# Two local attention layers on one core: rotation on GpSimd alone, one key buffer a batch, mixed values by DMA, masks in 64x64 tiles, orders written out slot by slot

## Chip, cores, metric

The kernel runs on one core of a Trainium2 chip. The metric is the device time of one execution in microseconds, lower is better; several runs of a kernel give a median. Engines are named as in the profile: PE is TensorE, DVE is VectorE, ACT is ScalarE, POOL is GpSimd, SP is SyncE.

## What is computed

A global attention layer (4 sequences of 1024 tokens, width 128, 16 heads of 8) with modulated layer norms, then a block of two local attention layers, which this change is about. Of the reference, without reshapes:

```python
def shift_token(t):                       # the second half of the channels one token back
    t1, t2 = jnp.split(t, 2, axis=-1)
    return jnp.concatenate([t1, pad_one_token(t2)], axis=-1)

def rotary_xpos(q, k):                    # DIM_HEAD = 64
    q = q * cos * scale + rotate_half(q) * sin * scale
    k = k * cos / scale + rotate_half(k) * sin / scale

def local_attention(q, k, v):             # WINDOW = 64: own window and the one before
    sim = jnp.einsum('bhwid,bhwjd->bhwij', bq * 8.0, bk)
    sim = jnp.where((i < j) | (i > j + WINDOW) | (j == -1), -finfo.max, sim)
    return jnp.einsum('bhwij,bhwjd->bhwid', softmax(sim), bv)

def _layer(x, ...):                       # run twice, 8 heads, inner width 512
    q, k, v = jnp.split(shift_token(x) @ wqkv, 3, axis=-1)
    q, k = rotary_xpos(l2norm(q) * qs, l2norm(k) * ksc)
    x = x + local_attention(q, k, v) @ wo
    h = layernorm(shift_token(x)) * lg + lb
    a, g = jnp.split(h @ w1 + b1, 2, axis=-1)          # 341 hidden channels each
    return x + (a * gelu(g)) @ w2 + b2
```

All of it is float32 in the local layers, except the masks.

## The kernel before

The first 804 us (preparation, global attention, and a finishing stage of which lines 803 to 874 are a part) stay as they are. `transformer_phase` computes the local layers. Its unit of work is a **tile** of 128 tokens, that is two windows: 8 tiles a sequence, 4 sequences, 2 layers, so 64 tiles. Its feed-forward part works on **chunks** of 512 tokens (four tiles), 16 in all.

Every engine walks through **slots** in an order written out by hand, and only semaphores tie the engines together. Slot s starts tile s, and takes later steps of the tiles before it. The steps of a tile, with the lines of before:

- PE projects values (`ps_vo`, L1163) and queries and keys (`ps_qk`, L1214). ACT squares (L1342), DVE sums the squares (L1483) and clips them (L1487), ACT takes logarithm and exponential (L1297, L1301), DVE corrects the inverse root in three small steps (L1442 to L1447) and multiplies, which gives `unit` (L1452).
- The rotation: POOL computes `unit` times cosine (L1538, two instructions of 512 elements) and swapped halves times sine (`turn_sin`, L1545, four of 256); DVE adds the two (L1475, `turned`). PE turns the eight 128x128 blocks (L1151, "the turn"), ACT keeps them as `q_t` and `k_t` (L1291, L1292) and copies the last 64 keys into the next tile's buffer (L1317), for the next tile's window before.
- PE writes the masks into `ps_sim` (L1172, two bf16 matmuls of 128x128 on 512 columns) and adds the similarities (L1181, 16 matmuls on 64x64 tiles). DVE takes the row maximum (L1463) and subtracts it (L1467), ACT takes the exponential (L1349), PE turns the probabilities into `ps_turn` (L1193), ACT keeps them (L1324).
- PE weighs the values (L1228, L1230, 16 matmuls; the last matmul output goes into `ps_sim` again), DVE divides by the sum (L1494, L1499), PE turns the heads (L1205), ACT keeps them (L1334). The odd window of a tile takes its values from `v_aug`, the even one from `v_mix`, which holds the values with the halves exchanged. ACT writes both: one copy of 128 rows and two of 64 rows (L1310 to L1312). Both tensors have 8 places, one a tile of a sequence.

The steps of a chunk, once four tiles are through: PE's output projection (L1108, eight instructions), DVE adds the input (L1375, L1378), PE centres (L1113), ACT squares, PE takes the variance (L1118), ACT the inverse root (L1257, L1260), DVE four norm steps (L1395 to L1404: the first, third and fourth read two SBUF tensors, the second `ps_mid` and one SBUF tensor), ACT scales into `mid_h` (L1265). Then three gates (PE L1127, each copied by ACT L1273), two gelus on ACT with a table load ahead and behind (L1281 to L1283), three linear parts (PE L1136, DVE product L1411), the down projection (PE L1141) and DVE's residual (L1417). All of these matmuls use the one PSUM bank `ps_mid`, so each waits until the one before has been read. DVE's `shift` (L1433, two copies from SBUF to SBUF) makes the shifted input of a chunk.

In before, `position()` gives each chunk step a quarter of a slot: in a group of four slots the output projection, centring and variance stand in the first slot, the gates in the second (`mid_h` at its start, the third gate at its end) and the linear and down steps in the last two. `iterate` runs eight slots at a time; iterations 2 and 3, and 5 to 7 of nine, are hardware loops (`Fori`), the others are written out. DVE's add of the rotation stands behind the shifted similarities and ahead of the sum of squares of the next tile; ACT's `q_t` and `k_t` stand ahead of the logarithm.

## Time and profile before

| | |
|---|---|
| median of 3 runs | 1694.36 us (1692.63 to 1695.75) |
| the profiled execution | 1690.39 us, of which the span of the records 1688.6 us |
| mean granted TensorE clock | 0.943 of full speed |
| busy over the span | PE 1465.1 us, DVE 1298.1, ACT 1215.4, POOL 424.4 |
| local layers | from 804 us to the end |

A busy time counts an engine's instructions; the time between them is put down to whoever released the next one. PE's matmuls overlap, and the end of each is modelled, so on PE the distance from start to start says more than the duration. A row of the timeline gives the start, the duration of the merged instructions and their count, and in brackets the idle time before, with its releaser. The granted clock is what the chip let TensorE run at; 1.00 is 2.4 GHz and 0.50 is 1.2 GHz.

### The profile page before, as it was taken

What the parts mean: (1) busy time and instruction counts of PE and PEld (TensorE: products, weight loads), DVE (VectorE), ACT (ScalarE), POOL (GpSimd) and SP (SyncE); (2) the same over time, 40 slices, a digit from 0 to 9 for tenths busy, and PEclk for the clock granted to TensorE, in tenths of its full rate; (3) what the DMA queues carried; (4) which work ended last, traced back from release to release, by engine and by line L of the source; (5) the groups of instructions that cost most, each with busy time, mean ns of one, the idle gap of its engine ahead of it and who ended that gap; (6) DMA issues with size and microseconds to landing.
All of it is one profiled execution on the core that took longest, in us unless ns stands there. A gap on an engine that the chain in (4) does not pass through costs nothing. (4 is left out here: it accounts for less than half of the span.)

```text
span 1688.6 us, 30976 instructions
## 1 busy us (share of the span) xinstructions
PE 1465.1 (87%) x10846; PEld 612.5 (36%) x10846; DVE 1298.1 (77%) x1633; ACT 1215.4 (72%) x2149; POOL 424.4 (25%) x604
## 2 busy tenths in 40 slices
PE   6679999999899999966678999888999988989875
PEld 4212222222122222212345555455555544545542
DVE  4579999999899999906467887777878776877752
ACT  4428888888788888877457767777676776667742
POOL 3312000000000000002344344343443443334410
PEclk9859999999999999998789999999999999999996
DMA  3951111111111110012000000000000000000001
GB/s 113 277 162 33 33 33 33 33 33 33 33 33 33 36 36 14 20 42 71 1 1 1 1 2 1 1 0 0 1 2 1 1 2 2 1 2 1 1 13 37
DMA packets 37522, 49.55 MB, mean 29 GB/s; under 512 B 7779, under 2 KB 19213, under 8 KB 37261
## 3 DMA queue, kind: packets, MB, share of 16 engines
q1 hardware_dynamic: 37389, 47.74, 9.8%
q8 instruction: 89, 1.46, 0.4%
q14 instruction: 44, 0.36, 0.1%
HBM read 24.26 MB, written 23.07 MB: 28 GB/s over the span
## 5 line engine op out<-in xcount | busy, mean ns | idle before, releaser
L608 DVE TENSOR_REDUCE row_max<-ps_max 128x1 f32<-128x1024 f32 x512 | 603.0, 1219 | 40.1 <-PE ps_max L643 35.6
L580 ACT ACTIVATE probs<-ps_score 128x512 f32<-128x512 f32 x1024 | 528.8, 603 | 91.4 <-PE ps_score L670 91.2
L643 PE MATMUL ps_max<-k_stack,q_stack 48*128 48x512 bf16 x1024 | 352.5, 400 | 12.3 <-PEq L82 7.8
L670 PE MATMUL ps_score<-q_stack,k_stack 51*128 51x512 bf16 x1024 | 310.9, 386 | 36.3 <-ACT probs L580 24.7
L1538 POOL TENSOR_TENSOR turned<-unit,table 128x512 f32<-128x512 f32 x128 | 160.3, 1274 | 485.3 <-DVE unit L1452 485.3
L684 PE MATMUL ps_out<-probs,v_slots 128*16 128x512 f32 x2048 | 274.6, 603 | 0.0
L670 PEld LDWEIGHTS ps_score<-q_stack,k_stack 51*128 51x128 bf16 x1024 | 76.4, 94 | 365.7 <-ACT probs L580 320.0
L1475 DVE TENSOR_TENSOR turned<-turned,turn_sin 128x1024 f32<-128x1024 f32 x64 | 78.4, 1225 | 134.5 <-POOL turn_sin L1545 134.5
L1545 POOL TENSOR_TENSOR turn_sin<-unit,table 128x256 f32<-128x256 f32 x256 | 178.0, 730 | 0.0
L504 POOL TENSOR_TENSOR max_parts<-zeros,row_max 128x16 bf16<-128x16 f32 x32 | 7.4, 231 | 583.3 <-DVE row_max L608 583.3
L1214 PE MATMUL ps_qk<-wqkv,shifted 128*128 128x512 f32 x256 | 123.8, 607 | 4.2 <-DVE unit L1452 4.2
L643 PEld LDWEIGHTS ps_max<-k_stack,q_stack 48*128 48x128 bf16 x1024 | 75.1, 94 | 108.3 <-DVE row_max L608 97.4
L1151 PE MATMUL ps_turn<-identity,turned 128*128 128x128 f32 x512 | 79.9, 306 | 32.0 <-DVE turned L1475 24.9
L1228 PE MATMUL ps_sim<-v_mix,probs_t 128*64 128x65 f32 x1024 | 75.3, 227 | 31.3 <-ACT probs_t L1324 31.0
L1291 ACT ACTIVATE q_t<-ps_turn 128x512 f32<-128x512 f32 x64 | 37.9, 593 | 87.4 <-PE ps_turn L1151 86.9
L1228 PEld LDWEIGHTS ps_sim<-v_mix,probs_t 128*64 128x64 f32 x1024 | 66.1, 140 | 80.9 <-ACT probs_t L1324 44.5
L1342 ACT ACTIVATE f_squares<-ps_qk 128x1024 f32<-128x1024 f32 x64 | 65.7, 1026 | 40.2 <-PE ps_qk L1214 40.2
L1483 DVE TENSOR_REDUCE norms<-f_squares 128x16 f32<-128x1024 f32 x64 | 77.6, 1213 | 9.1 <-ACT f_squares L1342 8.6
L1463 DVE TENSOR_REDUCE top<-ps_sim 128x8 f32<-128x1024 f32 x64 | 77.9, 1217 | 6.8 <-PE ps_sim L1181 6.3
L1151 PEld LDWEIGHTS ps_turn<-identity,turned 128*128 128x128 f32 x512 | 62.8, 155 | 51.1 <-DVE turned L1475 42.0
L1324 ACT ACTIVATE probs_t<-ps_turn 128x1024 f32<-128x1024 f32 x64 | 65.7, 1026 | 21.2 <-PE ps_turn L1193 20.9
L1452 DVE TENSOR_TENSOR unit<-ps_qk,inv_norm 128x1024 f32<-128x1024 f32 x64 | 78.3, 1224 | 2.6
(162 smaller groups left out, 2238.0 us busy)
## 6 DMA issues: line engine op xcount, KB each, us to landing
part_rows<-qk_parts SPq DMA_DIRECT2D x48, 256.0 KB, 6.4
head_rows<-head_out SPq DMA_DIRECT2D x32, 256.0 KB, 2.1
q_stack<-part_rows SPq DMA_DIRECT2D x32, 192.0 KB, 3.6
k_stack<-part_rows SPq DMA_DIRECT2D x32, 192.0 KB, 4.3
x_tok<-in_L_attn_x_dram SPq DMA_DIRECT2D x8, 256.0 KB, 3.2
q_stack<-max_rows SPq DMA_DIRECT2D x128, 3.0 KB
numer<-head_rows SPq DMA_DIRECT2D x4, 512.0 KB, 5.0
denom<-head_rows SPq DMA_DIRECT2D x4, 512.0 KB, 6.5
```

The source lines that it names most:

```text
L580: nc.scalar.activation(probs[:, n % RING, h], ps_score[slot % BANKS][:, :], ACT.Exp, scale=ATT_SCALE).then_inc(bank_read, 1)
L608: nc.vector.tensor_reduce(row_max[:, c, q, h:h + 1], ps_max[k % 2][:, :, :].rearrange("p a k -> p (a k)"), AX.X, ALU.max).then_inc(max_tak ...
L643: mm = nc.tensor.matmul(ps_max[k % 2][:, half, :], t["q_stack"][rows, 2 * j + pair, q * P:(q + 1) * P], t["k_stack"][rows, 2 * j + pair, h ...
L670: nc.tensor.matmul(ps_score[slot % BANKS][:, :], t["k_stack"][rows, 2 * j + pair, k * P:(k + 1) * P], t["q_stack"][rows, 2 * j + pair, c * ...
L684: mm = nc.tensor.matmul(ps_out[32 * h:32 * h + VW, :], t["v_slots"][:, j, k, h, :], probs[:, n % RING, h], start=(k == 0), stop=(k == KT - 1))
L1151: mm = nc.tensor.transpose(ps_turn[:, k * P:(k + 1) * P], turned[:, i % 2, k * P:(k + 1) * P], t["identity"][:, :])
L1214: mm = nc.tensor.matmul(ps_qk[:, w * INNER:(w + 1) * INNER], own, wqkv[:, tile_layer, w * INNER:(w + 1) * INNER], start=True, stop=True)
L1228: nc.tensor.matmul(out[0:64], probs_t[:, i % 2, h, 0:64], v_mix[:, i, h, :], start=True, stop=True)
L1452: nc.vector.tensor_tensor(unit[:, i % 2, :].rearrange("p (h d) -> p h d", d=LD), ps_qk[:, :].rearrange("p (h d) -> p h d", d=LD), guess.re ...
L1475: nc.vector.tensor_tensor(turned[:, i % 2, :], turned[:, i % 2, :], turn_sin[:, :], ALU.add).then_inc(rotated, 1)
L1538: nc.gpsimd.tensor_tensor(a_out[:, w], x[:, w], tab(0)[:, w].broadcast_to((P, LH, LD)), ALU.mult).then_inc(rope_step, 1)
L1545: nc.gpsimd.tensor_tensor(b_out[:, w, :, d:d + LD // 2], x[:, w, :, e:e + LD // 2], tab(1)[:, w, :, d:d + LD // 2].broadcast_to((P, LH, LD ...
```

## The change

Everything stands in `transformer_phase` and in the mask constant.

- **Rotation.** POOL does all of it: the cosine product as one instruction of 1024 elements, the two halves of the sine product with 512 each, and the add. DVE's add is gone.
- **Keys.** `k_t` holds the 1024 keys of a sequence behind 64 zero columns, in one buffer. A window reads 128 columns at its place, so ACT's copy of 64 keys is gone, and the order of the two halves in the similarities is "before, own" for both windows. ACT keeps `k_t` first and `q_t` second.
- **Values.** ACT writes `v_aug` only. SP copies its two halves, exchanged, into `v_mix` by two DMAs a tile. Both tensors have 5 places now, used in turn, and PE waits for the DMAs of the tile and of the one before.
- **Masks.** 64x128 constants, written by four bf16 matmuls on 64x64 tiles.
- **Heads.** One DVE multiply of 512 elements instead of two of 256.
- **Orders.** No loops: every engine's list of slots is written out, with functions named after the steps. The places of the chunk steps are other ones. With s the slot, in groups of four: "variance slot" (centring, variance), "gates slot" (norm steps, `mid_h`, all three gates), "gelu slot" (first two linear parts, gelus), "down slot" (third linear part, down projection, output projection of the next chunk, `shift`). The turn is PE's last attention step of a slot, and a tile is turned one slot after its projection instead of two.

The diff, cut to its core:

```diff
+V_RING = 5
-        k_t = sb("k_t", [P, 2, 4, P + WINDOW])
-        v_aug = sb("v_aug", [P, TPB, LH, LD + 1])
-        v_mix = sb("v_mix", [P, TPB, LH, LD + 1])
+        k_t = sb("k_t", [P, 4, WINDOW + N])
+        v_aug = sb("v_aug", [P, V_RING, LH, LD + 1])
+        v_mix = sb("v_mix", [P, V_RING, LH, LD + 1])
...
         def _(sp):
+            for n in range(TILES):
+                i, ahead = n % V_RING, (n + 1) % V_RING
+                sp.wait_ge(v_kept, n + 1)
+                after(sp, values_done, n + 2 - V_RING)
+                after(sp, v_mixed[n % 2], 32 * (n // 2))
+                for dst, src in ((v_mix[0:64, ahead], v_aug[64:P, i]), (v_mix[64:P, i], v_aug[0:64, i])):
+                    sp.dma_start(dst, src).then_inc(v_mixed[n % 2], 16)
...
-                mask = masks[:, 0 if i == 0 else 1, :]
-                for bank in range(2):
-                    nc.tensor.matmul(ps_sim[:, bank, :], t["identity_bf"][:, :],
-                                     mask.rearrange("p (a k) -> p a k", a=1).broadcast_to((P, 4, P)),
-                                     start=True, stop=False, skip_group_check=True)
+                for win in range(2):
+                    for bank in range(2):
+                        at = slice(64 * bank, 64 * bank + 64)
+                        mask = masks[at, 1 if i == 0 and win == 0 else 0, :]
+                        nc.tensor.matmul(ps_sim[64 * win:64 * win + 64, bank, :], t["identity_bf"][at, at],
+                                         mask.rearrange("p (a k) -> p a k", a=1).broadcast_to((64, 4, P)),
+                                         start=True, stop=False, skip_group_check=True)
...
-                nc.scalar.activation(v_mix[0:64, i, :, 0:LD], src[0:64], ACT.Copy)
-                nc.scalar.activation(v_mix[64:P, (i + 1) % TPB, :, 0:LD], src[64:P], ACT.Copy).then_inc(v_kept, 1)
-                nc.scalar.activation(k_t[:, (i + 1) % 2, :, P:], k_t[:, i % 2, :, WINDOW:P], ACT.Copy)
+                nc.scalar.activation(k_t[:, :, WINDOW + P * i:WINDOW + P * (i + 1)], src[:, 1], ACT.Copy)
+                nc.scalar.activation(q_t[:, n % 2], src[:, 0], ACT.Copy).then_inc(turn_kept, 1)
...
-                after(dve, rope_step, 6 * n + 6)
-                nc.vector.tensor_tensor(turned[:, i % 2, :], turned[:, i % 2, :], turn_sin[:, :], ALU.add
-                                        ).then_inc(rotated, 1)
+                nc.gpsimd.tensor_tensor(a_out, x, cos.broadcast_to((P, 2, LH, LD)), ALU.mult).then_inc(rope_step, 1)
+                after(pool, rotated, n)
+                for half in range(2):
+                    d, e = half * LD // 2, (1 - half) * LD // 2
+                    nc.gpsimd.tensor_tensor(b_out[:, :, :, d:d + LD // 2], x[:, :, :, e:e + LD // 2],
+                                            sin[:, :, :, d:d + LD // 2].broadcast_to((P, 2, LH, LD // 2)),
+                                            ALU.mult).then_inc(rope_step, 1)
+                pool.wait_ge(rope_step, 3 * n + 3)
+                nc.gpsimd.tensor_tensor(turned[:, n % 2, :], turned[:, n % 2, :], turn_sin[:, :], ALU.add
+                                        ).then_inc(rotated, 1)
```

The order on ACT, which the diff shows whole only in its new form (s is the slot, the second argument how many slots the step comes after its tile or its chunk's first tile):

```python
for s in SLOTS:
    keep_v(tile(s, 0));           gelu(chunk(s, 10))
    keep_probs(tile(s, 3));       square_mid(chunk(s, 8));   scale_mid(chunk(s, 9))
    square_qk(tile(s, 0));        keep_gate(chunk(s, 9), 0); keep_gate(chunk(s, 9), 1)
    keep_heads(tile(s, 4));       exponentials(tile(s, 2));  invert_norms(tile(s, 0))
    keep_gate(chunk(s, 9), 2);    keep_qk(tile(s, 1));       root_mid(chunk(s, 8))
```

What moves on DVE around the four norm steps (`mid_h`, `mid_h`, `mid_sq`, `mid_c`; `unit` starts the rotation on POOL). Before, in the slot of the variance and gates:

```order
L1494 RECIPROCAL inv_sum<-ps_sim 128x8
L1499 TENSOR_TENSOR heads<-ps_sim,inv_sum 128x256 x2
L1395 SCALAR_TENSOR_TENSOR mid_h<-mid_sq 128x512
L1398 SCALAR_TENSOR_TENSOR mid_h<-ps_mid,mid_h 128x512
L1401 SCALAR_TENSOR_TENSOR mid_sq<-mid_h,mid_sq 128x512
L1404 TENSOR_TENSOR mid_c<-mid_c,mid_sq 128x512
L1442 SCALAR_TENSOR_TENSOR norms<-inv_norm 128x16
L1445 TENSOR_TENSOR norms<-norms,clipped 128x16
L1447 SCALAR_TENSOR_TENSOR inv_norm<-norms,inv_norm 128x16
L1452 TENSOR_TENSOR unit<-ps_qk,inv_norm 128x1024
L1463 TENSOR_REDUCE top<-ps_sim 128x8
```

Now, at the start of the gates slot:

```order
L1383 SCALAR_TENSOR_TENSOR norms<-inv_norm 128x16
L1386 TENSOR_TENSOR norms<-norms,clipped 128x16
L1388 SCALAR_TENSOR_TENSOR inv_norm<-norms,inv_norm 128x16
L1393 TENSOR_TENSOR unit<-ps_qk,inv_norm 128x1024
L1444 SCALAR_TENSOR_TENSOR mid_h<-mid_sq 128x512
L1447 SCALAR_TENSOR_TENSOR mid_h<-ps_mid,mid_h 128x512
L1450 SCALAR_TENSOR_TENSOR mid_sq<-mid_h,mid_sq 128x512
L1453 TENSOR_TENSOR mid_c<-mid_c,mid_sq 128x512
L1402 TENSOR_REDUCE top<-ps_sim 128x8
L1406 TENSOR_TENSOR f_probs<-ps_sim,top 128x1024
```

The norm steps stood behind the division of the heads and ahead of the inverse norms and `unit`; now they stand behind `unit` and ahead of the next tile's row maximum.

On DVE around `shift` (`shifted`). Before, in the fourth slot of a group:

```order
L1494 RECIPROCAL inv_sum<-ps_sim 128x8
L1499 TENSOR_TENSOR heads<-ps_sim,inv_sum 128x256 x2
L1433 COPY shifted<-xa 64x512 x2
L1442 SCALAR_TENSOR_TENSOR norms<-inv_norm 128x16
L1445 TENSOR_TENSOR norms<-norms,clipped 128x16
L1447 SCALAR_TENSOR_TENSOR inv_norm<-norms,inv_norm 128x16
L1452 TENSOR_TENSOR unit<-ps_qk,inv_norm 128x1024
L1375 TENSOR_TENSOR x_mid<-ps_mid,xa 64x512
```

Now, in the down slot:

```order
L1388 SCALAR_TENSOR_TENSOR inv_norm<-norms,inv_norm 128x16
L1393 TENSOR_TENSOR unit<-ps_qk,inv_norm 128x1024
L1459 SCALAR_TENSOR_TENSOR hidden<-ps_mid,b,hidden 128x512
L1459 SCALAR_TENSOR_TENSOR hidden<-ps_mid,b,hidden 85x512
L1368 COPY shifted<-xa 64x512 x2
L1402 TENSOR_REDUCE top<-ps_sim 128x8
L1406 TENSOR_TENSOR f_probs<-ps_sim,top 128x1024
```

The copies stood ahead of `unit`; now they stand behind the `unit` of the slot before and ahead of the row maximum.

On PE around the gates (`ps_mid<-mid_h,w`; `ps_sim<-v_mix,probs_t` is the first of the 16 matmuls that weigh the values). Before:

```order
L1172 MATMUL ps_sim<-masks,identity_bf 128x512 x2
L1181 MATMUL ps_sim<-k_t,q_t 64x128 x16
L1193 MATMUL ps_turn<-identity,f_probs 128x128 x8
L1127 MATMUL ps_mid<-mid_h,w 128x512
L1205 MATMUL ps_vo<-identity,heads 128x128 x4
L1214 MATMUL ps_qk<-wqkv,shifted 128x512 x2
L1127 MATMUL ps_mid<-mid_h,w 128x512
L1228 MATMUL ps_sim<-v_mix,probs_t 64x65
```

Now, in the gates slot:

```order
L1159 MATMUL ps_mid<-mid_sq,mean 128x512
L1067 MATMUL ps_vo<-wqkv,shifted 128x512
L1112 MATMUL ps_turn<-identity,f_probs 128x128 x8
L1093 MATMUL ps_sim<-masks,identity_bf 64x512 x4
L1100 MATMUL ps_sim<-k_t,q_t 64x128 x16
L1073 MATMUL ps_qk<-wqkv,shifted 128x512 x2
L1138 MATMUL ps_vo<-identity,heads 128x128 x4
L1168 MATMUL ps_mid<-mid_h,w 128x512 x2
L1168 MATMUL ps_mid<-mid_h,w 85x512
L1126 MATMUL ps_sim<-v_mix,probs_t 64x65
```

Two gates stood between attention steps and the third behind the weighing; now the three stand together ahead of the weighing.

## Rows read from the trace of the kernel before

**Rows 1.** busy times of one stretch: us and instruction counts of PE, PEld, DVE, ACT, POOL, then PEclk, DMA:

```profile
804.00:1689.00 885.00, 760.70 (x6400) 435.35 (x6400) 632.63 (x1014) 588.26 (x953) 335.38 (x384) 0.94 0.01 3
```

**Rows 2.** line 1452 over the whole span (min/median/max ns), and its eighth start:

```profile
L1452 DVE TENSOR_TENSOR unit<-ps_qk,inv_norm x64: 1223/1224/1226, 814.6 to 1607.3; 128x1024 f32<-128x1024 f32 x64
...
895.87 1.23 DVE L1452 TENSOR_TENSOR unit<-ps_qk,inv_norm 128x1024 f32<-128x1024 f32 x1
```

**Rows 3.** timeline of a tile (start, us; idle before and who ended it), DVE, POOL, ACT:

```profile
1210.24 1.22 DVE L1452 TENSOR_TENSOR unit<-ps_qk,inv_norm 128x1024 f32<-128x1024 f32 x1
...
1211.55 2.50 POOL L1538 TENSOR_TENSOR turned<-unit,table 128x512 f32<-128x512 f32 x2 [8.11 <-DVE unit L1452]
1214.00 2.79 POOL L1545 TENSOR_TENSOR turn_sin<-unit,table 128x256 f32<-128x256 f32 x4
...
1216.82 1.23 DVE L1475 TENSOR_TENSOR turned<-turned,turn_sin 128x1024 f32<-128x1024 f32 x1 [2.96 <-POOL turn_sin L1545]
...
1219.23 0.60 ACT L1291 ACTIVATE q_t<-ps_turn 128x512 f32<-128x512 f32 x1 [0.94 <-PE ps_turn L1151]
...
1221.42 1.23 DVE L1452 TENSOR_TENSOR unit<-ps_qk,inv_norm 128x1024 f32<-128x1024 f32 x1
```

**Rows 4.** timeline of the finishing stage, DVE and POOL; line 874 over the span:

```profile
763.67 0.68 DVE L861 TENSOR_TENSOR inv_step<-denom,inverse 128x512 f32<-128x512 f32 x1
763.83 1.64 POOL L803 TENSOR_TENSOR context<-numer,inverse 128x512 f32<-128x512 f32 x1 [10.06 <-DVE inverse L864]
764.39 1.63 DVE L864 SCALAR_TENSOR_TENSOR inverse<-inv_step,inverse 128x512 f32<-128x512 f32 x1
...
776.46 1.27 POOL L803 TENSOR_TENSOR context<-numer,inverse 128x512 f32<-128x512 f32 x1 [4.07 <-DVE inverse L864]
...
777.02 1.00 DVE L874 TENSOR_SCALAR xa<-c_normed,mod 128x512 f32<-128x512 f32 x1
...
L874 DVE TENSOR_SCALAR xa<-c_normed,mod x8: 546/994/998, 777.0 to 802.8; 128x512 f32<-128x512 f32 x8
```

**Rows 5.** stretch 1395 to 1400 us, columns as in rows 1:

```profile
1395.00:1400.00 5.00, 3.97 (x11) 2.54 (x12) 1.70 (x6) 1.50 (x4) 0.00 (x0) 0.50 0.03 7
```

**Rows 6.** timeline of PE in two stretches:

```profile
1228.03 0.27 PE L1228 MATMUL ps_sim<-v_mix,probs_t 128*64 128x65 f32 x1 [1.94 <-ACT probs_t L1324]
...
1229.25 1.09 PE L1151 MATMUL ps_turn<-identity,turned 128*128 128x128 f32 x8
...
1237.88 2.74 PE L1141 MATMUL ps_mid<-hidden,w 128*128 128x512 f32 x6
...
1242.57 3.60 PE L1108 MATMUL ps_mid<-heads_t,wout 128*128 128x512 f32 x8
...
1395.12 1.97 PE L1151 MATMUL ps_turn<-identity,turned 128*128 128x128 f32 x8 [3.35 <-issue]
1398.00 5.09 PE L1108 MATMUL ps_mid<-heads_t,wout 128*128 128x512 f32 x8 [0.91 <-issue]
```

**Rows 7.** groups by line, 860 to 1600 us (total us, mean ns), POOL:

```profile
L1545 POOL TENSOR_TENSOR turn_sin<-unit,table 128x256 f32<-128x256 f32 x235 | 163.5, 731 | 0.0
L1538 POOL TENSOR_TENSOR turned<-unit,table 128x512 f32<-128x512 f32 x118 | 147.8, 1275 | 435.4 <-DVE unit L1452 435.4
```

**Rows 8.** timeline of ACT around the two gelus:

```profile
1222.77 1.28 ACT L1281 ACT_TABLE_LOAD   x1
...
1226.96 1.02 ACT L1324 ACTIVATE probs_t<-ps_turn 128x1024 f32<-128x1024 f32 x1
```

**Rows 9.** groups by line, 860 to 1600 us, ACT and DVE; one gate in PE's timeline:

```profile
L1273 ACT ACTIVATE hidden<-ps_mid,b 128x512 f32<-128x512 f32 (+1 forms) x42 | 28.7, 683 | 5.8 <-PE ps_mid L1127 5.8
...
L1265 ACT ACTIVATE mid_h<-mid_c,ln_b,ln_g 128x512 f32<-128x512 f32 x14 | 11.4, 813 | 26.4 <-DVE mid_c L1404 26.4
...
L1404 DVE TENSOR_TENSOR mid_c<-mid_c,mid_sq 128x512 f32<-128x512 f32 x14 | 9.7, 692 | 0.5
...
1210.60 1.13 PE L1127 MATMUL ps_mid<-mid_h,w 128*128 128x512 f32 x2 [0.43 <-ACT mid_h L1265]
```

796 lines of the change are left out of this document (388 added, 408 removed).

## Prediction

> **What bounds the kernel now.** I read the stretch table first, then the timelines of four tiles, then single rows. The local attention layers fill the last 885 us of the span, and TensorE, VectorE and ScalarE are busy for 761, 633 and 588 of them [rows 1]: no engine is full, so the orders and the waits set the pace. 64 tiles pass one behind the other; their `unit` multiplies start from 814.6 to 1607.3 us, 12.6 us a tile [rows 2]. Behind the start of the last one lie 1688.6 - 1607.3 = 81.3 us.
>
> A fast tile takes 11.18 us from one `unit` to the next (1210.24 to 1221.42), and the timeline gives its chain [rows 3]: `unit` 1.22, GpSimd's products 2.50 and 2.79, then VectorE's add, for which VectorE had stood still for 2.96 us, TensorE's turn, ScalarE's q_t (1219.23) and k_t, logarithm and exponential, three small VectorE steps, `unit`. ScalarE works in written order: the exponential of tile n+1 stands behind q_t and k_t of tile n. In the other tiles the feed-forward steps of a chunk stand in the same orders.
>
> Two more things are to be seen. First, **VectorE and GpSimd stop each other** in some pairs. In the finishing stage a product on GpSimd (763.83) began while VectorE worked on two SBUF inputs (763.67, 0.68 long) and took 1.64, where 1.27 is usual. The next VectorE operation, again with two SBUF inputs (764.39), took 1.63, and ended 0.55 after GpSimd. The scaling of `xa`, with one SBUF source (777.02), took 1.00 and ended 0.29 after GpSimd's product (776.46 + 1.27); its shortest was 0.546 [rows 4]. In the local layers GpSimd now works only beside VectorE operations that read PSUM, and the add waits for it. Second, **TensorE's clock**: after a stop of 3.35 us the granted clock was 0.50, which is 1.2 of 2.4 GHz, the turn took 1.97 instead of 1.09 and the output projection 5.09 instead of 3.60; after a stop of 1.94 the turn was 1.09 [rows 5, 6].
>
> **The change part by part.** *Rotation on GpSimd.* One product over 1024 elements, two over 512, one add over 1024. GpSimd took 1.275 for 512 and 0.731 for 256 elements [rows 7], that is 0.19 and 0.00213 an element. My estimates are 2.4 + 1.3 + 1.3 + 2.4, with self-waits 7.5 us; 7.3 to 8.0. VectorE loses the add of 1.23 and the wait ahead of it.
>
> *Value and key copies.* ScalarE loses two copies and a short one a tile; they lie beside the path in the slots that bind below. The DMAs in their place have three slots, some 30 us, until the values are weighed, and SP has nothing else to do then: nothing.
>
> *Masks.* Two matmuls of 512 columns become four on 64x64 tiles. I take 0.3 us for them; 0.2 if four run together, 0.9 if one after the other (0.43 is the spacing of 512 columns: 3.60 for eight instructions, less a tail of 0.16 [rows 6]). They are on the path twice a group, so the ends are -0.2 and +1.2 a group.
>
> By the Trainium skill (TensorEngine Tiling (Array Packing), Key Properties) tiles work in parallel and a change of the tiling mode drains the engine, so masks in the similarity's own mode would be at the lower end. No row shows masks in that form; the sum doesn't rest on it.
>
> *Tiles without a chunk.* The new ScalarE order puts the exponential ahead of q_t and k_t. What binds then is a loop over two slots: rotation 7.5, turn 1.1, k_t and q_t 1.1, turned probabilities with masks and similarity 2.3, projection 1.9, squares 1.05, sums and clip 1.45, logarithm and exponential 0.6, small steps and `unit` 1.85, hand-overs 0.4. That is 19.3, or 9.7 a tile. The first seven intervals took 895.87 - 814.6 = 81.3 us [rows 2]; seven of 9.7 are 68: **-13 us**, from -9 to -15.
>
> *Groups of four tiles with a chunk.* Fourteen follow, 1607.3 - 895.9 = 711.4 us or 50.8 each, the stops at loop ends (3.35, [rows 6]) included. In the new order I follow the path from the turn at the end of one slot to that of the next. TensorE's own spacings are 0.93 for a turn (1.09 less the tail), 0.86 for one matmul of 512 columns, 1.72 for two, 1.34 for masks and similarity, 0.44 for the heads, 1.15 for the weighing (1228.03 to 1229.25, rounded down for the first, cold one).
> - Gates slot: turn and kept keys 2.2; the root of the variance, two ScalarE steps, 1.35; four norm steps 2.9 (0.69 each); `mid_h` 0.81; all three gates now stand together ahead of the weighing, and each waits for the copy of the one before, 1.13 + 0.68 + 1.13 + 0.68 + 0.97; weighing 1.15; hand-overs 0.3. Sum 13.3 [rows 9].
> - Gelu slot: turn, kept keys and values 2.6; both gelus with two table loads 4.19 (1222.77 to 1226.96 [rows 8]); behind them in ScalarE's order the kept probabilities 0.92 and the squares 1.03; sums and clip 1.4; first hidden product 0.74; its linear step 0.97; weighing 1.15. Sum 13.0.
> - Down slot, TensorE alone: turn and values 1.79, 0.5 until the keys are kept, probabilities 0.93, masks and similarity 1.34, linear 0.86, projection 1.72, down 2.58, heads 0.44, weighing 1.15. Sum 11.3.
> - Variance slot: turn 0.93, out 3.44, values 0.86, probabilities 0.93, masks and similarity 1.34, centring 0.86, projection 1.72, heads 0.44, weighing 1.15. Sum 11.7.
>
> That is 49.3; where the exponential comes late 49.7; I take 49.5. By itself the new order gains 1.3 us a group.
>
> *The stops.* The norm steps now stand directly behind `unit` in VectorE's order, and `unit` is what starts the rotation. Before, they stood ahead of `unit`, while GpSimd was idle. Three of the four have two SBUF inputs. By rows 4, whoever begins first finishes, the other follows with 0.55 (a norm step) or 1.15 (a half product) left. In the gates slot `unit` ends 3.3 us after the turn and the root 0.2 later: the first norm step waits for the long product until 5.75, the third for a half product, the fourth for the other, and the last ends at 9.8 instead of 6.4: **+3.4 on the path**. In the gelu slot the clip meets the end of the rotation, +0.4 (0 if so small an operation isn't held). In the down slot the two `shift` copies, of one source as the scaling of `xa`, meet two half products and hold up the shifted similarities, for which the weighing waits: +0.8. The variance slot waits for the late rotation: +0.2. From 49.5 that is 54.3; the later turn takes 0.3 from the gates slot: 54.0.
>
> The Trainium skill (SBUF — State Buffer, § SBUF: two separate sides) has this as a rule: one pair of ports is lent to VectorE or GpSimd for a whole instruction, and a VectorE operation with two SBUF inputs or in a two-port mode needs it. By that rule the trace agrees (1.63 for an operation of 0.69).
>
> *The clock.* TensorE has 7.2 us of work between the turn and the gates (0.93 + 0.86 + 0.86 + 0.93 + 1.34 + 1.72 + 0.44, tail 0.16), and `mid_h` comes at 10.7: a stop of 3.5. In the gelu slot it stops for 3.1 to 3.5, behind the gelus. 3.35 dropped the clock, 1.94 did not [rows 6]. One drop makes two or three instructions 0.7 to 0.9 longer. I take 1.8 at 0.6, twice a group: **+2.2**, from 0 to 4.8.
>
> *After the last tile* the steps of chunks 14 and 15 follow each other as before, and no rotation runs beside their norm steps: 0, from -2 to +3.
>
> **Sum.** 14 x (54.0 + 2.2) = 786.8, less 2 because the first group lacks linear and down steps, is 785; minus 711.4 it is +73; with -13, **+60 us**. On the profiled execution's 1690.4 that is 1750; on the median of 1694.4, 0.2% above it, 1754. I put down **1752**.
>
> **Rivals.** *No stops*, the case on the other side, faster. The norm steps and copies pass beside the rotation undisturbed. For it: the pairs of rows 4 are few, and lie in another stage. Against it: all of them were held, in three kinds of pair. A group is 49.5, with one drop of the clock at most: 14 x 49.5 - 2 - 711.4 = -20, with -13 it is -33: 1661. The sign turns at 51.9 a group, that is if stops and clock cost under 2.4 of the 6.7 that I put on them.
>
> *Stops, but the clock stays high.* The gaps are near the length at which it fell. 54.0 a group gives +43 - 13 = +30: 1724. If the root ends before the rotation begins, 0.2 us apart in my working, the first norm step goes first, 0.9 less a group: 1712.
>
> *GpSimd keeps VectorE out for its four operations in a row.* In rows 4 it had one operation at a time, so they show only that GpSimd gets in between two of VectorE's. The gates slot gains 3.7, the down slot 2.6: 60.3 a group, 1812, and 1843 with the clock.
>
> *The mixed values come late*, so that the DMAs don't do their work in time: a landing would have to take over 25 us. I give it no chance worth a number.
>
> **How the numbers follow.** Stops and clock drops (1735 to 1780) 0.44; stops with a high clock (1700 to 1735) 0.19; no stops, or a third of them (1640 to 1690) 0.22; about level 0.05; ports held through (1790 to 1850) 0.10. The range leaves out the far half of the last and a few of the fastest: 1662 to 1805. A measurement of this kernel tells about 0.2%, or 3.4 us, from no change: faster 0.22, same 0.05, slower 0.73.
>
> **What would show it.** GpSimd's operations at 2.4, 1.3, 1.3 and 2.4 us. The first, third and fourth norm step at 1.5 to 2.7 us instead of 0.69, and still 0.69 for the second, which reads PSUM; `shift` copies longer than before; GpSimd's own operations longer at the same places. First tiles under 10 us from `unit` to `unit`, gates slots of 16 to 18. Turns or gates at half speed behind TensorE stops of over 3 us. Wrong, if the norm steps stay at 0.69: then it is 1661. Wrong also, if a path binds that I hold for slack: the weighing behind the shifted similarities in the gates slot, or the masks.

## The result: 1810 us, slower by 7 per cent, and the profile after

The changed kernel took 1810.46 us (median of 4 runs, 1810.08 to 1816.43) against 1693.49 beside it: ratio 1.0705, 95% interval 1.0687 to 1.0722. That is 117 us more, where 60 were forecast; 1810 lies just above the range (1662 to 1805). The direction was right, the size was not.

The stretch of the local layers, to be read against [rows 1] (busy us and counts of PE, PEld, DVE, ACT, POOL, then PEclk and DMA):

```profile
804.00:1809.00 1005.00, 801.60 (x6526) 457.81 (x6525) 635.03 (x878) 500.22 (x760) 477.63 (x256) 0.88 0.09 20
```

Up to 804 us nothing changed. The stretch is 120 us longer, TensorE's busy time is 41 us longer, and its granted clock here went from 0.94 to 0.88. From the 64 starts of `unit` the 120 us come out: the first start is 3.8 us earlier (810.74 for 814.58), the first seven intervals take 70.0 us for 81.3, the fourteen groups of four 846.7 for 711.4, and what lies behind the last start 81.0 for 81.3. So -3.8 - 11.3 + 135.3 - 0.3 = +119.9, the difference of the spans (119.8). **All of the loss is in the groups of four: 60.5 us each for 50.8.**

The gates slot of one group, from `unit` to `unit` (start, duration, idle time before and who ended it):

```profile
1198.91 1.23 DVE L1393 TENSOR_TENSOR unit<-ps_qk,inv_norm 128x1024 f32<-128x1024 f32 x1
...
1200.21 2.36 POOL L1528 TENSOR_TENSOR turned<-unit,table 128x1024 f32<-128x1024 f32 x1 [4.70 <-DVE unit L1393]
...
1200.37 2.75 DVE L1444 SCALAR_TENSOR_TENSOR mid_h<-mid_sq 128x512 f32<-128x512 f32 x1 [0.24 <-ACT mid_sq L1292]
...
1202.54 3.38 POOL L1532 TENSOR_TENSOR turn_sin<-unit,table 128x512 f32<-128x512 f32 x2
...
1203.16 0.69 DVE L1447 SCALAR_TENSOR_TENSOR mid_h<-ps_mid,mid_h 128x512 f32<-128x512 f32 x1
...
1203.88 0.92 DVE L1450 SCALAR_TENSOR_TENSOR mid_sq<-mid_h,mid_sq 128x512 f32<-128x512 f32 x1
1204.84 1.63 DVE L1453 TENSOR_TENSOR mid_c<-mid_c,mid_sq 128x512 f32<-128x512 f32 x1
1205.99 2.68 POOL L1536 TENSOR_TENSOR turned<-turned,turn_sin 128x1024 f32<-128x1024 f32 x1
...
1207.37 1.13 PE L1168 MATMUL ps_mid<-mid_h,w 128*128 128x512 f32 x2 [3.50 <-ACT mid_h L1298]
...
1209.27 2.08 PE L1168 MATMUL ps_mid<-mid_h,w 128*128 128x512 f32 x2 [0.78 <-ACT hidden L1306]
...
1212.12 2.00 PE L1168 MATMUL ps_mid<-mid_h,w 128*85 128x512 f32 x2 [0.78 <-ACT hidden L1306]
...
1217.58 1.23 DVE L1393 TENSOR_TENSOR unit<-ps_qk,inv_norm 128x1024 f32<-128x1024 f32 x1
```

(Lines left out between rows are marked by dots.) The first norm step starts 0.16 us behind GpSimd's long product and ends 0.55 behind that product's end: 2.75 us for 0.69. The second reads `ps_mid` and isn't held. The third ends behind the first half product, the fourth behind the second, and GpSimd's second half product and its add lose time to them as well (3.38 for two halves, usually 2.5; 2.68 for 2.36). TensorE stands still for 3.50 us; its first gate is at full speed, and the second and third are at half, 2.08 and 2.00 for 1.13 and 1.09. The second and third are so in all fourteen groups; the first gate is at full speed in seven and at half in seven, whose gates slots take 19.3 us or more where this one takes 18.7. The four norm steps over the whole span, and the copies of the layer whose input is `xb` (min/median/max ns):

```profile
L1444 DVE SCALAR_TENSOR_TENSOR mid_h<-mid_sq x16: 692/2748/2881, 895.0 to 1776.5; 128x512 f32<-128x512 f32 x16
...
L1447 DVE SCALAR_TENSOR_TENSOR mid_h<-ps_mid,mid_h x16: 691/691/692, 897.8 to 1777.3; 128x512 f32<-128x512 f32 x16
...
L1450 DVE SCALAR_TENSOR_TENSOR mid_sq<-mid_h,mid_sq x16: 691/918/924, 898.6 to 1778.0; 128x512 f32<-128x512 f32 x16
...
L1453 DVE TENSOR_TENSOR mid_c<-mid_c,mid_sq x16: 693/1626/1631, 899.5 to 1778.7; 128x512 f32<-128x512 f32 x16
...
L1368 DVE COPY shifted<-xb x16: 407/1087/2483, 1238.2 to 1662.3; 64x512 f32<-64x512 f32 x16
```

GpSimd's own operations, by line (total us, mean ns):

```profile
L1532 POOL TENSOR_TENSOR turn_sin<-unit,table 128x512 f32<-128x512 f32 x128 | 173.0, 1373 | 0.0
L1536 POOL TENSOR_TENSOR turned<-turned,turn_sin 128x1024 f32<-128x1024 f32 x64 | 156.0, 2438 | 5.0
L1528 POOL TENSOR_TENSOR turned<-unit,table 128x1024 f32<-128x1024 f32 x64 | 151.4, 2365 | 463.9 <-DVE unit L1393 463.9
```

Then the end of the gelu slot and the down slot of the same group:

```profile
1227.05 2.08 PE L1177 MATMUL ps_mid<-mid_h,w 128*128 128x512 f32 x2 [3.18 <-DVE hidden L1459]
...
1230.98 1.97 PE L1081 MATMUL ps_turn<-identity,turned 128*128 128x128 f32 x8
...
1232.57 1.22 DVE L1393 TENSOR_TENSOR unit<-ps_qk,inv_norm 128x1024 f32<-128x1024 f32 x1
...
1233.87 2.38 POOL L1528 TENSOR_TENSOR turned<-unit,table 128x1024 f32<-128x1024 f32 x1 [7.73 <-DVE unit L1393]
...
1236.20 2.50 POOL L1532 TENSOR_TENSOR turn_sin<-unit,table 128x512 f32<-128x512 f32 x2
...
1237.56 0.75 DVE L1459 SCALAR_TENSOR_TENSOR hidden<-ps_mid,b,hidden 85x512 f32<-85x512 f32 x1 [3.11 <-PE ps_mid L1177]
...
1238.23 3.24 DVE L1368 COPY shifted<-xb 64x512 f32<-64x512 f32 x2
...
1238.77 2.41 POOL L1536 TENSOR_TENSOR turned<-turned,turn_sin 128x1024 f32<-128x1024 f32 x1
...
1241.50 1.23 DVE L1402 TENSOR_REDUCE top<-ps_sim 128x8 f32<-128x1024 f32 x1
```

Behind a stop of 3.18 us the second linear part and the turn run at half clock. The turn therefore ends 0.88 later, everything behind it on TensorE too, the third hidden product starts 4.99 us behind `unit`, and the two `shift` copies then meet GpSimd's second half product and its long add: the second copy waits for an add of 2.41 us. They take 3.24 us instead of 0.84, ahead of the row maximum on which the weighing depends. Late by 0.88, and the copies fall into a worse place by another 1.4 (with the turn in time they take 1.82): the price of the clock does not end where the clock comes back. Ten of the fourteen down slots are so, at 15.7 us; in the others with copies it is 13.4.

### The profile page after: what moved, and what is told of

Its sections match the earlier page's. It is cut to its first block and busy times, and to the rows that moved or that the text cites. A ratio compares the mean times of both kernels' runs of the same rounds, so it can differ in the third digit from the quotient of the medians.

```text
span 1808.4 us, 30523 instructions
## 1 busy us (share of the span) xinstructions
PE 1507.6 (83%) x10974; PEld 636.9 (35%) x10974; DVE 1302.1 (72%) x1505; ACT 1128.5 (62%) x1957; POOL 566.8 (31%) x476
## 3 DMA queue, kind: packets, MB, share of 16 engines
q1 hardware_dynamic: 47629, 64.78, 13.2%
q8 instruction: 92, 1.51, 0.3%
## 5 line engine op out<-in xcount | busy, mean ns | idle before, releaser
L1528 POOL TENSOR_TENSOR turned<-unit,table 128x1024 f32<-128x1024 f32 x64 | 151.4, 2365 | 463.9 <-DVE unit L1393 463.9
L1532 POOL TENSOR_TENSOR turn_sin<-unit,table 128x512 f32<-128x512 f32 x128 | 173.0, 1373 | 0.0
L1168 PE MATMUL ps_mid<-mid_h,w 128*128 128x512 f32 (+1 forms) x96 | 90.8, 1046 | 80.7 <-ACT mid_h L1298 55.8
L1536 POOL TENSOR_TENSOR turned<-turned,turn_sin 128x1024 f32<-128x1024 f32 x64 | 156.0, 2438 | 5.0
L1414 DVE RECIPROCAL inv_sum<-ps_sim 128x8 f32<-128x8 f32 x64 | 13.2, 206 | 150.5 <-PE ps_sim L1128 150.0
L1126 PE MATMUL ps_sim<-v_mix,probs_t 128*64 128x65 f32 x1024 | 92.8, 258 | 24.6 <-DVE f_probs L1406 24.4
L1262 ACT ACTIVATE k_t<-ps_turn 128x512 f32<-128x512 f32 x64 | 38.0, 593 | 117.9 <-PE ps_turn L1081 117.7
L1126 PEld LDWEIGHTS ps_sim<-v_mix,probs_t 128*64 128x64 f32 x1024 | 83.6, 170 | 74.9 <-issue 73.8
L1177 PE MATMUL ps_mid<-mid_h,w 128*128 128x512 f32 (+1 forms) x96 | 63.7, 751 | 49.8 <-DVE hidden L1459 49.8
L1128 PE MATMUL ps_sim<-v_aug,probs_t 128*64 128x65 f32 x1024 | 93.3, 259 | 0.0
```

Of the source, the lines that this page charges most:

```text
L1126: nc.tensor.matmul(out[0:64], probs_t[:, n % 2, h, 0:64], v_mix[:, i, h, :], start=True, stop=True)
L1128: mm = nc.tensor.matmul(out[64:P], probs_t[:, n % 2, h, 64:P], v_aug[:, i, h, :], start=True, stop=True)
L1168: nc.tensor.matmul(ps_mid[0:width, :], w1[:, place(c)[0], HID + at:HID + at + width], mid_h[:, :], start=True, stop=True).then_inc(gate_do ...
L1528: nc.gpsimd.tensor_tensor(a_out, x, cos.broadcast_to((P, 2, LH, LD)), ALU.mult).then_inc(rope_step, 1)
L1532: nc.gpsimd.tensor_tensor(b_out[:, :, :, d:d + LD // 2], x[:, :, :, e:e + LD // 2], sin[:, :, :, d:d + LD // 2].broadcast_to((P, 2, LH, LD ...
L1536: nc.gpsimd.tensor_tensor(turned[:, n % 2, :], turned[:, n % 2, :], turn_sin[:, :], ALU.add).then_inc(rotated, 1)
```

## The experiments

All times below are medians beside runs of the kernel before in the same series (1690.5 to 1693.5 us). The mean length of each slot, from the starts of `unit` in the profiled execution (14 groups; the slot is named by the chunk step in it, from the `unit` ahead of it to its own):

| kernel | variance | gates | gelu | down | group | us |
|---|---|---|---|---|---|---|
| before (other slots) | – | – | – | – | 50.8 | 1693.5 |
| after | 12.0 | 19.0 | 14.6 | 14.9 | 60.5 | 1810.5 |
| norm steps over `ps_mid` | 12.0 | 12.7 | 13.3 | 13.2 | 51.3 | 1687.9 |
| copies one slot earlier | 12.5 | 19.2 | 16.2 | 11.9 | 59.7 | 1803.6 |
| both | 12.5 | 12.7 | 15.6 | 12.0 | 52.8 | 1710.7 |
| add back on VectorE | 12.2 | 19.4 | 15.2 | 14.5 | 61.4 | 1828.8 |
| filler matmuls in the stops | 12.0 | 16.5 | 13.2 | 13.2 | 55.0 | 1736.3 |
| hidden product first | 12.0 | 18.5 | 10.9 | 13.2 | 54.7 | 1737.6 |
| `ps_mid`, copies two slots earlier | 12.5 | 12.7 | 14.3 | 12.0 | 51.5 | 1689.1 |
| the same, filler in the gelu slot | 12.5 | 12.7 | 13.2 | 11.5 | 49.9 | 1669.4 |
| `ps_mid`, copies, hidden product first | 12.5 | 12.7 | 10.9 | 11.5 | 47.6 | 1635.8 |
| the same, add on VectorE | 12.2 | 12.8 | 11.0 | 12.6 | 48.5 | 1651.2 |
| the same without it, gates spread | 12.5 | 11.5 | 11.2 | 11.5 | 46.7 | 1625.6 |

Theory at the start: the held norm steps and copies, and the clock that falls in the stops of TensorE which they make. Rival: the new order itself sets the pace, and what is held lies beside it.

**Norm steps that read PSUM.** The same four steps, with the results in between written into `ps_mid`, so that each has one PSUM input (stt and tt stand for `scalar_tensor_tensor` and `tensor_tensor`):

```diff
-    stt(out=mid_h,  in0=mid_sq, scalar=-0.5, in1=mid_sq, mult, mult)
-    stt(out=mid_h,  in0=ps_mid, scalar=EPS,  in1=mid_h,  add,  mult)
-    stt(out=mid_sq, in0=mid_h,  scalar=1.5,  in1=mid_sq, add,  mult)
-    tt(mid_c, mid_c, mid_sq, mult)
+    stt(out=ps_mid, in0=ps_mid, scalar=EPS,  in1=mid_sq, add,  mult)
+    stt(out=ps_mid, in0=ps_mid, scalar=-0.5, in1=mid_sq, mult, mult)
+    stt(out=ps_mid, in0=ps_mid, scalar=1.5,  in1=mid_sq, add,  mult)
+    tt(mid_c, ps_mid, mid_c, mult)
```

> The changed kernel, with its four norm steps written so that each reads ps_mid and one SBUF tensor (the intermediate results go into ps_mid), same values up to rounding. Theory (stops by the shared SBUF side, and the clock that falls in the stop of TensorE that they make): the four steps take 2.8 to 3.1 us together instead of 6.1, TensorE's stop ahead of the gates shrinks from 3.5 to under 1, the gates are at 1.13 instead of 2.08; gates slot 18.7 to about 14.2, 14 groups x 4.5 = 63 us less: 1747 us (1735 to 1765). If only the stops count and the clock falls all the same: 14 x 3.2 = 45 less, 1765. Rival (the new order paces the slot, the held steps lie beside the path): 1800 to 1812.

1687.85 us, ratio 0.9989 (0.9959 to 1.0019): not 63 but 123 us less. The whole loss is gone, and with it the rival. The timeline of a gates slot (`unit` started at 1204.22), and the linear part of the gelu slot:

```profile
1205.68 0.70 DVE L1444 SCALAR_TENSOR_TENSOR ps_mid<-ps_mid,mid_sq 128x512 f32<-128x512 f32 x1 [0.24 <-ACT mid_sq L1292]
...
1206.41 0.70 DVE L1447 SCALAR_TENSOR_TENSOR ps_mid<-ps_mid,mid_sq 128x512 f32<-128x512 f32 x1
...
1207.15 0.70 DVE L1450 SCALAR_TENSOR_TENSOR ps_mid<-ps_mid,mid_sq 128x512 f32<-128x512 f32 x1
...
1207.88 0.69 DVE L1453 TENSOR_TENSOR mid_c<-ps_mid,mid_c 128x512 f32<-128x512 f32 x1
...
1209.47 1.13 PE L1168 MATMUL ps_mid<-mid_h,w 128*128 128x512 f32 x2 [0.29 <-ACT mid_h L1298]
...
1211.38 1.13 PE L1168 MATMUL ps_mid<-mid_h,w 128*128 128x512 f32 x2 [0.78 <-ACT hidden L1306]
...
1213.28 1.09 PE L1168 MATMUL ps_mid<-mid_h,w 128*85 128x512 f32 x2 [0.78 <-ACT hidden L1306]
...
1226.41 1.12 PE L1177 MATMUL ps_mid<-mid_h,w 128*128 128x512 f32 x2 [3.18 <-DVE hidden L1459]
```

0.70 us each, with the same rotation beside them; TensorE's stop is 0.29 us and all gates are at full speed. The gates slot lost 6.3 us, of which the steps themselves are 3.2 (2.75 + 0.69 + 0.92 + 1.63 against 2.79) and the rest the clock. I had priced one slow gate; and two things in other slots weren't in my sum: behind the same stop of 3.18 us the linear part now ran at full speed in thirteen of the fourteen groups (1.12 for 2.08), and with the turn in time the copies took 1.82 instead of 3.24.

**Copies one slot earlier**, in the gelu slot ahead of the first hidden product (on VectorE):

```diff
-                if chunk(s, -1) is not None:      # behind the third hidden product
-                    shift(chunk(s, -1))
+                if chunk(s, -2) is not None:      # ahead of gated_hidden(chunk(s, 10), 0)
+                    shift(chunk(s, -2))
```

> The changed kernel, with the two shift copies one slot earlier on VectorE (gelu slot, ahead of the first hidden product, where VectorE waits and GpSimd has ended). Theory (in the down slot the copies are held by the rotation and hold up the shifted similarities, for which the weighing waits): copies at 0.4 us each, down slot 15.7 to about 13 us, 14 x 2.7 = 38 less: 1772 us (1760 to 1782). Rival (the copies only fill time in which VectorE would wait for the similarities): down slot 15.2 or more, 1800 to 1812.

1803.58, ratio 1.0654 (1.0628 to 1.0680): 7 us less, neither 38 nor nothing. The copies are at 0.42 us each and the down slot lost 3.0; but the gelu slot gained 1.6 and the variance slot 0.5. I had taken VectorE for idle there. It isn't: in after the first hidden product follows the clip with no idle time (both gelus were finished before), so the copies stood on the path, and made TensorE's stop longer (4.06 us in a group, for 3.18). The clock now fell in all fourteen gelu slots, for eleven. Why the variance slot is longer is not shown.

**Both** edits:

> Both edits together (norm steps over ps_mid, shift copies early). Theory: the two stops stand in different slots, so the savings add: 1810 - 63 - 38 = 1709 us (1690 to 1735), what is left of the loss against 1693 being the clock in the gelu slot. Rival (one path behind the other takes over): the sum of both savings is reached by less than two thirds, over 1743.

1710.69, ratio 1.0113 (1.0089 to 1.0138). The number of the theory came out, but not by its sum: the norm steps gave 123, and the copies in that place took 23 back (gelu slot 15.6 for 13.3). Only 0.85 us of that slot's 2.3 are the copies themselves: TensorE's stop is 4.05 us for 3.18 in the thirteen groups that have them, and the linear part behind it took 1.92 to 2.08 us there, for 1.12. A total that fits is no proof of its terms; the table of slots is what told them apart.

**The add back on VectorE**, three products left on GpSimd:

```diff
-                nc.gpsimd.tensor_tensor(turned[:, n % 2, :], turned[:, n % 2, :], turn_sin[:, :], ALU.add)   # rope
+                if tile(s, 1) is not None:        # on VectorE, ahead of sum_norms
+                    add_turned(tile(s, 1))
```

> The changed kernel, with the rotation's add back on VectorE (between the shifted similarities and the sum of squares, as before), three products left on GpSimd (5.0 us of 7.4). Theory (any GpSimd work behind unit holds the norm steps, the add is not needed for it): the norm steps still take 5 to 6 us, the shift copies meet less; first tiles 11 instead of 10 us; 1790 to 1815. Rival (the length of the rotation on GpSimd is the cause): under 1750.

1828.76, ratio 1.0803 (1.0779 to 1.0827): slower than after. GpSimd works 5.1 us a tile instead of 7.5, and the norm steps still take 2.49, 0.69, 0.89 and 1.51 us (means), 5.6 together. So the amount of work on GpSimd is not the cause; that there is any behind `unit`, beside operations with two SBUF inputs, is.

**The clock by itself.** Held steps and copies stay; two matmuls that compute nothing needed fill the stops:

```diff
                 turn_heads(tile(s, 4))
+                if chunk(s, 9) is not None or chunk(s, 10) is not None:
+                    pe.wait_ge(probs_kept, min(s - 2, TILES))
+                    for _ in range(2):
+                        nc.tensor.matmul(ps_turn[:, 0:INNER], t["identity"][:, :], wqkv[:, 0, 0:INNER], ...)
```

> The changed kernel with its held norm steps and shift copies, and two added matmuls of 512 columns (identity times weights, into ps_turn, which is free there and is overwritten later) on TensorE behind the turned heads in the gates slot and in the gelu slot, where TensorE stood still for 3.5 and 3.18 us; they cost 1.7 us of that idle time and nothing else. It measures the clock's share by itself. Theory (the held steps cost 3.2 us in the gates slot, the rest of the loss is the clock that falls in the stops): gates, values and turn at full speed, gates slot 19.0 to about 16.3, gelu slot 14.6 to 13.2, down slot 14.9 to 13.4, a group 60.5 to 54.9, 14 x 5.6 = 78 less: 1732 us (1720 to 1750). Rival (the clock follows something else than TensorE's stops, or its drop lies beside the path): 1800 or more, with the granted clock at 0.88 in the local layers as now.

1736.29, ratio 1.0253 (1.0223 to 1.0282). **Adding work took 74 us away.** The norm steps are as long as in after, the gates are not:

```profile
1167.84 2.75 DVE L1449 SCALAR_TENSOR_TENSOR mid_h<-mid_sq 128x512 f32<-128x512 f32 x1 [0.24 <-ACT mid_sq L1297]
...
1170.62 0.69 DVE L1452 SCALAR_TENSOR_TENSOR mid_h<-ps_mid,mid_h 128x512 f32<-128x512 f32 x1
...
1171.34 0.92 DVE L1455 SCALAR_TENSOR_TENSOR mid_sq<-mid_h,mid_sq 128x512 f32<-128x512 f32 x1
...
1172.30 1.64 DVE L1458 TENSOR_TENSOR mid_c<-mid_c,mid_sq 128x512 f32<-128x512 f32 x1
...
1174.84 1.13 PE L1168 MATMUL ps_mid<-mid_h,w 128*128 128x512 f32 x2 [1.79 <-ACT mid_h L1303]
...
1176.74 1.13 PE L1168 MATMUL ps_mid<-mid_h,w 128*128 128x512 f32 x2 [0.78 <-ACT hidden L1311]
...
1178.65 1.09 PE L1168 MATMUL ps_mid<-mid_h,w 128*85 128x512 f32 x2 [0.78 <-ACT hidden L1311]
```

A group is 54.4 us in nine of fourteen and 55.0 on average, for 60.5; in three the clock fell all the same (56.9 to 58.5). The down slot lost 1.6 with it, though nothing was edited there: turn in time, copies at 1.82. This is the clock's share, 5.5 us a group. What is left to the norm-step version, 16.0 to 12.75 in the gates slot, is the held steps: 3.2.

**The first hidden product ahead of the sum of squares**, alone on after (VectorE, gelu slot):

```diff
+                if chunk(s, 10) is not None:
+                    gated_hidden(chunk(s, 10), 0)
                 if tile(s, 0) is not None:
                     sum_norms(tile(s, 0))
-                if chunk(s, 10) is not None:
-                    gated_hidden(chunk(s, 10), 0)
```

> The changed kernel, norm steps and shift copies held as they are; only the first hidden product stands ahead of the sum of squares on VectorE in the gelu slot. Theory (two separate prices: TensorE's stop in the gelu slot shrinks from 3.2 to about 1 us, so the clock stays there, and what the slow clock there does to the down slot goes too): gelu slot 14.6 to 10.9, down slot 14.9 to 13.4 or less, gates slot 19.0 unchanged; group 60.5 to 55.2, 14 x 5.3 = 74 less: 1736 us (1722 to 1755). Rival (the gelu slot's length and the down slot's are separate things, the shift copies stay held for 3.2 us whatever the clock): down slot 14.9 or more, over 1757.

1737.57, ratio 1.0286 (1.0266 to 1.0305). The gelu slot went to 10.9 us, the down slot to 13.2 with its copies at 1.82. The gates slot kept its held steps and its slow gates; it is 18.5 for 19.0, since the first gate is at full speed in all but one group. The prices of the two slots are separate in the main, and what the slow clock of the gelu slot does to the down slot goes with it.

**The add in the order of before.**

```diff
-                nc.vector.tensor_tensor(turned[:, i % 2, :], turned[:, i % 2, :], turn_sin[:, :], ALU.add)   # L1475
+                nc.gpsimd.tensor_tensor(turned[:, i % 2, :], turned[:, i % 2, :], turn_sin[:, :], ALU.add)   # behind L1545
```

> The kernel before, with only the rotation's add moved from VectorE to GpSimd (its orders, copies and masks unchanged; GpSimd's work a tile grows from 5.3 to about 7.7 us). There the norm steps stand ahead of unit, when GpSimd has nothing to do. Theory (the norm steps' place behind unit is the cause, not the rotation on GpSimd as such): norm steps stay at 0.69 us; the turn comes about 1 us later in the tiles in which the rotation is on the path: 1700 to 1750 us. Rival (a long rotation on GpSimd holds VectorE whatever the order): norm steps and copies of VectorE over 1.5 us, over 1780.

1745.51, ratio 1.0310 (1.0293 to 1.0327). By line, over the local layers (total us, mean ns), and one clip in the timeline:

```profile
L1485 DVE TENSOR_SCALAR clipped<-norms 128x16 f32<-128x16 f32 x64 | 48.7, 760 | 2.2
...
L1404 DVE TENSOR_TENSOR mid_c<-mid_c,mid_sq 128x512 f32<-128x512 f32 x16 | 11.1, 692 | 0.5
...
1086.21 2.27 DVE L1485 TENSOR_SCALAR clipped<-norms 128x16 f32<-128x16 f32 x1
```

The norm steps are at 0.69 beside a rotation of 7.8 us on GpSimd: there they stand ahead of `unit`. The loss is spread over the tiles, 12.3 us for 11.2 in the fast ones. There the clip, a step of 16 elements which takes 0.17 in every group of before, takes 2.27 to 2.29 in all fourteen groups; in the one shown it starts 0.10 us behind GpSimd's add, and the division of the heads follows it with no idle time. So this order has a stop of its own; how much of the 53 us is that and how much the longer rotation was not told apart. The two copies are at 0.42 each here in the groups.

**Copies two slots earlier**, in the gates slot behind the sum of squares, with the norm steps over `ps_mid`:

```diff
-                if chunk(s, -1) is not None:      # behind the third hidden product
-                    shift(chunk(s, -1))
+                if chunk(s, -3) is not None:      # behind sum_norms(tile(s, 0))
+                    shift(chunk(s, -3))
```

> The version over ps_mid for the norm steps (1688 us), with the two shift copies two slots earlier, in the gates slot behind the sum of squares, where VectorE waits 2.7 us for the weighed values and the rotation ends. Theory: copies off every path; down slot 13.4 to 11.6 as with the copies one slot earlier, gelu slot stays at 13.2 since nothing is added there, group 51.2 to 49.4, 14 x 1.8 = 25 less: 1663 us (1655 to 1672). Rival (the gelu slot lengthened in the version with the copies one slot earlier because of something that the early shift does to the projections, not because the copies stood in VectorE's order there): gelu slot over 14.5 us again, 1690 or more.

1689.09, ratio 0.9970 (0.9959 to 0.9982), where 1663 was expected. The copies are at 0.42 us and on no path, the down slot is down to 12.0, but the gelu slot takes 14.3. Its second linear part:

```profile
1231.19 1.88 PE L1177 MATMUL ps_mid<-mid_h,w 128*128 128x512 f32 x2 [3.18 <-DVE hidden L1459]
```

The stop is 3.18 us as in the norm-step version, and this time the clock fell, in all fourteen gelu slots. The slow work isn't the same in each: where the linear part was at 1.12 (five groups), the turn behind it was slow:

```profile
976.90 1.97 PE L1081 MATMUL ps_turn<-identity,turned 128*128 128x128 f32 x8
```

The rival (something in the projections) and the clock are told apart by the filler, in the gelu slot only (the same four lines as above, under `if chunk(s, 10) is not None`):

> The version with the norm steps over ps_mid and the copies in the gates slot (1689 us, its gelu slots at 14.3 us with the linear step at half clock behind a stop of 3.18 us), with two added matmuls of 512 columns into ps_turn in that stop. Theory (only the clock kept that version from the 1663 us that was expected of it): linear step at 1.12 instead of 1.88, gelu slot 14.3 to 13.2, group 51.5 to 49.9, 14 x 1.6 = 22 less: 1667 us (1660 to 1674). Rival (the longer gelu slot has another cause): 1682 or more.

1669.38, ratio 0.9882 (0.9865 to 0.9899): 20 us less by two useless matmuls, and the linear part is back at 1.12:

```profile
1163.72 1.98 PE L1220 MATMUL ps_turn<-wqkv,identity 128*128 128x512 f32 x4
1166.76 1.12 PE L1177 MATMUL ps_mid<-mid_h,w 128*128 128x512 f32 x2 [1.06 <-DVE hidden L1464]
```

**A version faster than both.** With the hidden product first, TensorE's stop in the gelu slot is gone by order instead of by filler. It is the version with the copies two slots earlier, with the move of `gated_hidden(chunk(s, 10), 0)` shown above:

> As the version with the norm steps over ps_mid and the copies in the gates slot, and in the gelu slot the first hidden product ahead of the sum of squares on VectorE, so that TensorE's second linear step and the weighing behind it can start earlier. Theory: the path of the gelu slot goes gelu, squares, sum, hidden product, linear, weighing; with the product first it loses about 1 us (the sum of squares 1.22 leaves the path, the product waits for both gelus): group 49.4 to 48.4, 1649 us (1640 to 1662). Rival (unit and the rotation, delayed by 0.75, are what the slot waits for): no gain or a loss, 1663 to 1675.

1635.75, ratio 0.9668 (0.9652 to 0.9684), against 1649 expected (1640 to 1662): the gelu slot fell from 14.3 to 10.9 us, where I had counted 1 us. The clock's price in that slot, which I had put at nothing, went too; by the filler it is 1.1 of the 3.4. In this order, the add back on VectorE (the edit shown above, on this version):

> The 1636 us version (norm steps over ps_mid, copies in the gates slot, hidden product first), with the rotation's add back on VectorE between the shifted similarities and the sum of squares. It asks what the add on GpSimd is worth in an order without stops. Theory (VectorE stands in every slot's path where the add goes, 1.23 us and a wait for GpSimd's products; what GpSimd saves, it saves on its own): gates slot +1.2, gelu slot 0 to +1, down and variance slot -0.5 to +0.5; 14 x 1.5 = 21 more: 1657 us (1640 to 1675). Rival (the turn waits for the rotation, and 6.2 instead of 7.4 us for it makes the slots shorter): under 1632.

1651.20, ratio 0.9766 (0.9748 to 0.9783): the add on GpSimd is worth 15 us here. Last, the gates spread on TensorE (first gate, turned heads, second gate, weighing, third gate, turn):

```diff
+                    gate(chunk(s, 9), 0)
                     turn_heads(tile(s, 4))
-                    for k in range(3):
-                        gate(chunk(s, 9), k)
+                    gate(chunk(s, 9), 1)
...
                     weigh_values(tile(s, 3))
+                    gate(chunk(s, 9), 2)
```

> The 1636 us version, with the three gates spread on TensorE: first gate, turned heads, second gate, weighing, third gate, turn, so that TensorE works while ScalarE copies a gate. Theory: the two waits of 0.78 us behind the gates are filled, the heads' turn 0.5 leaves the time ahead of the first gate only as far as mid_h isn't the later one; gates slot 12.75 to about 11.7, 14 x 1.05 = 15 less: 1621 us (1614 to 1630). Rival (the slot waits for unit or the rotation by then, or ScalarE's order holds the keys back): 1630 to 1640.

1625.58, ratio **0.9623 (0.9606 to 0.9639)**, the fastest kernel of the study, 65 us below before and 185 below after:

```profile
1131.27 1.13 PE L1168 MATMUL ps_mid<-mid_h,w 128*128 128x512 f32 x2 [0.73 <-ACT mid_h L1301]
1132.23 0.60 PE L1138 MATMUL ps_vo<-identity,heads 128*128 128x128 f32 x4
1133.18 1.13 PE L1168 MATMUL ps_mid<-mid_h,w 128*128 128x512 f32 x2 [0.34 <-ACT hidden L1309]
...
1135.32 1.09 PE L1168 MATMUL ps_mid<-mid_h,w 128*85 128x512 f32 x2
```

The wait behind the first gate is 0.34 us for 0.78 and none is left behind the second; the slot takes 11.5. `mid_h` is now what TensorE waits for (0.73 us ahead of the first gate).

## Why the prediction missed the size

Slot by slot, my working up to the clock (stops in, clock high), beside the filler version's usual group, where the clock is high and the stops are in, and after:

| | gates | gelu | down | variance | group |
|---|---|---|---|---|---|
| forecast without clock | 16.6 | 13.4 | 12.1 | 11.9 | 54.0 |
| filler version, usual group | 16.0 | 13.2 | 13.4 | 11.9 | 54.4 |
| after, mean | 19.0 | 14.6 | 14.9 | 12.0 | 60.5 |

- **GpSimd's operations**, 7.5 us forecast: 2.37, 1.26 at least and 1.37 on average for a half, 2.34 at least and 2.44. Right.
- **Masks**, 0.3: from their start to the similarities' it is 0.24. Right, and small. The masks, the key buffer and the mixed values (2.3 us to landing, three slots of time) weren't tried one by one; nothing waits for the DMAs in the trace.
- **Tiles without a chunk**, -13: -11.3, 10.0 us a tile. Right. The 3.8 us before the first `unit` weren't forecast.
- **The stops by the shared SBUF side.** The pattern of [rows 4] came exactly: whoever is first finishes, the other follows with 0.55 or 0.29 left, the second norm step isn't held. +3.4 forecast in the gates slot, 3.2 measured by the norm-step version. The clip in the gelu slot, +0.4, was held in none of the groups (0.18 us at most) and its slot was 0.2 shorter than forecast.

  The Trainium skill (SBUF — State Buffer, § SBUF: two separate sides) has the rule that a VectorE operation with two SBUF inputs and a GpSimd operation exclude each other for a whole instruction. The trace and the norm-step version agree with it on both sides: 2.75 us with two SBUF inputs, 0.70 with one of them in PSUM, beside the same product.
- **The copies**, +0.8 in the down slot: with a high clock they take 1.82 instead of 0.84, that is +1.0. But the down slot was 13.4, not 12.1: I had worked it out for TensorE alone, and third hidden product, copies, row maximum, subtraction and weighing are a path through VectorE. Without copies the slot takes 11.5. Their whole price is 1.9, twice what I put down.
- **The clock, +2.2: this is the step that failed.** Between the averages of after and of the filler version it is 5.5, against the latter's usual group 6.1. In all three of its factors I was low. The chance, 0.6: it fell in all fourteen gates slots and in eleven of fourteen gelu slots. The price of 1.8: in the gates slot it is two gates and the weighing, 2.7 (18.67 to 15.96), and 3.4 in the seven groups whose first gate is slow as well; in the gelu slot 1.8 (14.97 to 13.17). And what I left out: a slot in which the clock is back, the down slot, pays 2.3 (15.67 to 13.37), because the late turn pushes the copies under GpSimd's add. 2.7 + 1.8 + 2.3 = 6.8 in the group shown, less in those whose gelu slot kept the clock. The length of the stops, 3.5 and 3.1 to 3.5 us, was forecast rightly (3.50 and 3.18); what fell behind them was not.

In the sum: 14 x (60.5 - 54.4) = 85 for 31 is 54 more, the slots' own 14 x 0.4 are 6, the first tiles 2, the first start -4: 1752 becomes 1810, where it was measured. That the slots' own sum is only 0.4 off is partly luck: gates -0.6, gelu -0.2 and down +1.3 against the forecast cancel.

Of the rivals, "stops, but the clock stays high" (1724) is nearly the filler version, 1736, in which the clock still fell in three groups. "No stops" (1661) is the version with free norm steps and copies and a filler in the gelu slot, 1669. The rival that gave 1812 named another mechanism (GpSimd holding the ports through four operations) and is wrong though its number is near: GpSimd let VectorE in between each two operations.

The range failed for the same reason: I took the clock's cost as between 0 and 4.8 a group by counting slow instructions, and gave no room for what a late turn does to a queue two steps on.
